# Projection stage of a two-layer transformer block: float32 products turned into three float32r products of split operands

**Profile.** One profiled execution on the slowest core, in us unless ns is written; L12 is line 12 of the kernel. 1 busy time (PEld: TensorE's weight loads), 2 busy tenths in 40 slices (PEclk: granted clock), 3 DMA queues, 4 the chain that ended last, 5 costly groups with the idle time before them and its releaser, 6 DMA issues.

```text
span 2025.6 us, 31440 instructions
## 1 busy us (share of the span) xinstructions
PE 1817.4 (90%) x11960; PEld 1042.6 (51%) x11960; DVE 1352.1 (67%) x1826; ACT 1095.8 (54%) x2066; POOL 301.2 (15%) x246
## 2 busy tenths in 40 slices
PE   6989888888888888887888999999999997999998
PEld 5863333333333333333554555555555545888886
DVE  6878888888888888852665677777777721333333
ACT  3321777777777777774332266666666653333332
POOL 5433000000000000001111264000000001434433
PEclk9995999999999999999899599999999977999999
DMA  6595343334333343001679747474655101112110
GB/s 235 208 276 79 43 60 50 48 48 71 48 48 48 48 56 54 17 7 26 208 244 308 122 91 106 57 109 63 81 69 76 31 9 45 42 42 83 41 42 22
DMA packets 174874, 170.21 MB, mean 84 GB/s; under 512 B 79660, under 2 KB 132284, under 8 KB 172700
## 3 DMA queue, kind: packets, MB, share of 16 engines
q1 hardware_dynamic: 171164, 160.87, 39.6%
q0 software_dynamic: 1648, 5.13, 0.9%
q10 hardware_dynamic: 1936, 2.50, 0.4%
HBM read 95.71 MB, written 71.30 MB: 82 GB/s over the span
## 4 chain that ended last, share of the span: by engine, by line
PE 50%; issue 25%; DVE 9%; ACT 7%; DMA 4%; POOL 4%; ACTq 0%; SPq 0%; POOLq 0%; DVEq 0%
PE a_o_ps L894 13%; PE a_s L869 11%; ACT a_p L740 6%; DVE rmax L770 5%; PE g_down_ps L1720 4%; PE g_up_ps L1681 4%; PE g_gate_ps L1681 4%; PE r_pair_ps L533 3%; PE a_ring L847 2%; PE f_row_ps L1292 2%; PE r_v_ps L520 1%; DMA g_whole<-in_w_gate 1%; PE a_ring L882 1%; PE f_unit_ps L1318 1%; PE g_t_ps L1690 1%
## 5 line engine op out<-in xcount | busy, mean ns | idle before, releaser
L770 DVE TENSOR_REDUCE rmax<-a_ring 128x1 f32<-128x1024 f32 (+6 forms) x864 | 957.6, 1142 | 247.2 <-PE a_ring L818 127.0
L740 ACT ACTIVATE a_p<-a_s 128x512 f32<-128x512 f32 (+1 forms) x1632 | 843.4, 594 | 397.7 <-PE a_s L869 363.7
L894 PE MATMUL a_o_ps<-a_p,v 128*32 128x512 f32 (+3 forms) x3584 | 440.4, 571 | 0.0
L847 PE MATMUL a_ring<-k,q 62*128 62x512 f32 (+3 forms) x896 | 350.0, 469 | 31.9 <-DVE rmax L770 30.2
L869 PE MATMUL a_s<-a_q,a_k 64*128 64x512 f32 (+1 forms) x1088 | 324.4, 396 | 29.3 <-ACT a_p L740 29.3
L869 PE MATMUL a_s<-q,k 64*128 64x512 f32 (+1 forms) x1088 | 322.8, 394 | 29.6 <-ACT a_p L740 27.9
L847 PE MATMUL a_ring<-a_k,a_q 62*128 62x512 f32 (+3 forms) x896 | 323.3, 435 | 25.4 <-DVE rmax L770 23.8
L869 PEld LDWEIGHTS a_s<-a_q,a_k 64*128 64x128 f32 x1088 | 171.2, 193 | 215.8 <-ACT a_p L740 162.7
L869 PEld LDWEIGHTS a_s<-q,k 64*128 64x128 f32 x1088 | 169.0, 189 | 208.6 <-ACT a_p L740 155.7
L847 PEld LDWEIGHTS a_ring<-k,q 62*128 62x128 f32 x896 | 159.4, 204 | 64.6 <-DVE rmax L770 61.4
L847 PEld LDWEIGHTS a_ring<-a_k,a_q 62*128 62x128 f32 x896 | 145.9, 184 | 36.9 <-DVE rmax L770 34.4
(11 more groups left out here) (177 smaller groups left out, 2312.9 us busy)
## 6 DMA issues: line engine op xcount, KB each, us to landing
v<-v_scr SPq DMA_DIRECT2D x64, 256.0 KB, 12.7
q<-q_scr SPq DMA_DIRECT2D x96, 128.0 KB, 7.2
k<-k_scr SPq DMA_DIRECT2D x48, 256.0 KB, 9.1
a_q<-q_scr SPq DMA_DIRECT2D x96, 128.0 KB, 7.3
a_k<-k_scr SPq DMA_DIRECT2D x48, 256.0 KB, 9.3
v_scr<-r_v SPq DMA_DIRECT2D x8, 1024.0 KB, 4.6
q_scr<-r_parts SPq DMA_DIRECT2D x16, 512.0 KB, 4.8
k_scr<-r_parts SPq DMA_DIRECT2D x16, 512.0 KB, 3.5
```

Of the source, the lines that this page charges most:

```text
L740: nc.scalar.activation(probs[j % 2][:, h:h + heads, lo:hi], s_ps[n % SB][:, 0:heads * (hi - lo)].rearrange("p (n w) -> p n w", n=heads), A ...
L770: nc.vector.tensor_reduce(out, scores, AX.X, ALU.max).then_inc(ring_free, 1)
L847: last = nc.tensor.matmul(ps[:, bank, at:at + hi - lo], q[rows, qt // CT, h + i, qt % CT * P:(qt % CT + 1) * P], k[rows, h + i, lo:hi], st ...
L894: last = nc.tensor.matmul(o_ps[h * VW:(h + 1) * VW, lo:CH], va[g % VSETS][:, kt, h, :], probs[j % 2][:, h, lo:CH], start=kt == 0, stop=kt ...
```

**Old kernel.**

| | us |
|---|---|
| median of 3 runs | 2026.2 |
| lowest and highest | 2022.53 and 2027.47 |
| the profiled execution | 2027.41 |
| its span | 2025.6 |

**Reference program.**

```python
x = x + layernorm(attn_ref(layernorm(x), q_w, k_w, v_w, q_b, k_b, v_b, out_w, out_b))
x = x + layernorm(ffn_ref(layernorm(x), ln1_w, ln2_w, Wq, Wk, Wv, Wo, A, B, W_in_base, W_up_base, W_down))

def attn_ref(x, ...):      # rotary embedding, softmax over all keys
    ...
    return out @ out_w.T + out_b

def ffn_ref(hidden, ...):
    x = rmsnorm(hidden, ln1_w)
    attn = attention(x, Wq, Wk, Wv, Wo)          # causal
    mod = 0.1 * tanh(attn @ A)
    h = rmsnorm(hidden, ln2_w)
    gate = silu(h @ W_in_base.T + mod * (h @ A) @ B)
    return hidden + (gate * (h @ W_up_base.T)) @ W_down.T
```

**Modification.** The weights of the projection stage are split once on GpSimd into two float32r parts, and so are the turned attention output and the turned z of each chunk: ScalarE rounds the first part out of PSUM, and VectorE subtracts it from PSUM for the second. Every float32 product of the stage becomes three float32r products (first by first, first by second, second by first). Both parts of z are stored, 512 KB each per chunk, and the feed forward part loads both instead of splitting; its ScalarE and GpSimd splits are gone. The second part of its first chunk is loaded once attention 1 is over.

```diff
--- before.py
+++ after.py
@@ -63,6 +63,7 @@
 AHEAD = 2
 LN_EPS, RMS_EPS = 1e-5, 1e-6
 MOD_SCALE = 0.1
+HALF_PAIRS = ((0, 0), (0, 1), (1, 0))
 MASKED = -1e30
 
 
@@ -91,7 +92,7 @@
         p.v_scr = [nc.dram_tensor(f"v_scr{n}", (B * HALVES, P, CT * H * VW), F32, kind="Internal").ap() for n in range(2)]
         p.att_scr = [nc.dram_tensor(f"att_scr{n}", (GROUPS, S, GD), F32, kind="Internal").ap() for n in range(2)]
         p.u_scr = nc.dram_tensor("u_scr", (B * S, D), F32, kind="Internal").ap()
-        p.zT_scr = nc.dram_tensor("zT_scr", (D, B * S), F32, kind="Internal").ap()
+        p.zT_scr = nc.dram_tensor("zT_scr", (2, D, B * S), F32, kind="Internal").ap()
         p.ident = p.sb("ident", [P, P])
         p.pick = p.sb("pick", [P, 2, P], BF16)
         p.masks = [p.sb(f"mask{n}", [P, 2, P], BF16) for n in range(2)]
...
@@ -965,40 +965,49 @@
 
 
 class ProjectionInputs:
-
+    NAMES = ("out", "q2", "k2", "v2")
 
     def __init__(self, p, lasting):
         def sb(name, shape):
             return p.sb("f_" + name, shape, F32, lasting)
 
         self.p = p
-        self.w = {n: sb(f"w_{n}", [P, KC, D]) for n in ("out", "q2", "k2", "v2")}
+        self.w = [{n: p.sb(f"f_w_{part}_{n}", [P, KC, D], F32R, lasting) for n in self.NAMES} for part in ("hi", "lo")]
         self.ln1, self.obias = sb("ln1", [P, KC]), sb("obias", [P, D])
         self.att = [sb(f"att{h}", [P, CT, D]) for h in range(2)]
-        self.attT = [sb(f"attT{h}", [P, KC, CH]) for h in range(2)]
+        self.attT_hi = [p.sb(f"f_attT_hi{h}", [P, KC, CH], F32R, lasting) for h in range(2)]
         self.y, self.yn, self.u, self.z = ([sb(f"{n}{h}", [P, CT, D]) for h in range(2)] for n in ("y", "yn", "u", "z"))
-        self.zT = [sb(f"zT{h}", [P, KC, CH]) for h in range(2)]
+        self.zT_hi = [p.sb(f"f_zT_hi{h}", [P, KC, CH], F32R, lasting) for h in range(2)]
         self.att_in = [p.sem(f"f_att_in{h}") for h in range(2)]
-        self.loaded, self.scaled = p.sem("f_w_loaded"), p.sem("f_w_scaled")
+        self.loaded, self.split = p.sem("f_w_loaded"), p.sem("f_w_split")
+        self.steps = 0
 
     def prepare(self, pool):
+
         nc, a = self.p.nc, self.p.a
-        for n, t in self.w.items():
-            pool.dma_start(t[:], rows_in(a["w_" + n])).then_inc(self.loaded, 16)
+
+        def step(instruction):
+            self.steps += 1
+            instruction.then_inc(self.split, 1)
+            pool.wait_ge(self.split, self.steps)
+
+        whole = {n: self.z[j // KC][:, j % KC * KC:(j % KC + 1) * KC, :] for j, n in enumerate(self.NAMES)}
+        for n, t in whole.items():
+            pool.dma_start(t, rows_in(a["w_" + n])).then_inc(self.loaded, 16)
         pool.dma_start(self.ln1[:], a["ln1"]).then_inc(self.loaded, 16)
         pool.dma_start(self.obias[:], a["out_bias"]).then_inc(self.loaded, 16)
         pool.wait_ge(self.loaded, 16 * 6)
-        done = 0
-        for name in ("q2", "k2", "v2"):
+        for n, t in whole.items():
             for kc in range(KC):
-                t = self.w[name][:, kc, :]
-                nc.gpsimd.tensor_scalar(t, t, self.ln1[:, kc:kc + 1], None, ALU.mult).then_inc(self.scaled, 1)
-                done += 1
-                pool.wait_ge(self.scaled, done)
+                if n != "out":
+                    step(nc.gpsimd.tensor_scalar(t[:, kc, :], t[:, kc, :], self.ln1[:, kc:kc + 1], None, ALU.mult))
+            hi, lo = (part[n][:] for part in self.w)
+            step(nc.gpsimd.tensor_copy(hi, t))
+            step(nc.gpsimd.tensor_tensor(lo, t, hi.bitcast(F32), ALU.subtract))
 
     def ready(self, eng):
         eng.wait_ge(self.loaded, 16 * 6)
-        eng.wait_ge(self.scaled, 3 * KC)
+        eng.wait_ge(self.split, self.steps)
 
     def load_first(self, sp):
         for h in range(HALVES):
@@ -1021,7 +1030,9 @@
             return p.sem("f_" + name)
 
         w, obias, att, att_in = inputs.w, inputs.obias, inputs.att, inputs.att_in
-        attT, y, yn, u, z, zT = inputs.attT, inputs.y, inputs.yn, inputs.u, inputs.z, inputs.zT
+        y, yn, u, z = inputs.y, inputs.yn, inputs.u, inputs.z
+        attT = [[inputs.attT_hi[h], p.sb(f"f_attT_lo{h}", [P, KC, CH], F32R, ctx)] for h in range(2)]
+        zT = [[inputs.zT_hi[h], p.sb(f"f_zT_lo{h}", [P, KC, CH], F32R, ctx)] for h in range(2)]
         stats = [[sb(f"stats{j}{h}", [P, CT, 6]) for h in range(2)] for j in range(2)]
         mv = [[sb(f"mv{j}{h}", [P, CT, 2]) for h in range(2)] for j in range(2)]
         scaled, square = [sb(f"scaled{h}", [P, CT]) for h in range(2)], [sb(f"square{h}", [P, CT]) for h in range(2)]
@@ -1036,6 +1047,7 @@
 
         v_ones = sem("v_ones")
         att_turned, attT_done, z_turned, zT_done = sem("att_turned"), sem("attT_done"), sem("z_turned"), sem("zT_done")
+        attT_lo_done, zT_lo_done = sem("attT_lo_done"), sem("zT_lo_done")
         yps_done, y_done, yn_done, x1_done = sem("yps_done"), sem("y_done"), sem("yn_done"), sem("x1_done")
         stats_done, mv_done = [sem(f"stats_done{j}") for j in range(2)], [sem(f"mv_done{j}") for j in range(2)]
         sd_done, rstd_done = [sem(f"sd_done{j}") for j in range(3)], [sem(f"rstd_done{j}") for j in range(3)]
@@ -1078,8 +1090,9 @@
                     load(*ahead)
                 wait_apart(p, sp, u_done, CT * (n + 1))
                 sp.dma_start(p.u_scr[bass.ds(n * CH, CH), :].rearrange("(t p) c -> p t c", p=P), u[h][:]).then_inc(u_free[h], 16)
-                wait_apart(p, sp, zT_done, n + 2)
-                sp.dma_start(p.zT_scr[:, bass.ds(n * CH, CH)].rearrange("(k p) t -> p k t", p=P), zT[h][:]).then_inc(zT_free[h], 16)
+                wait_apart(p, sp, zT_lo_done, n + 2)
+                for part in range(2):
+                    sp.dma_start(p.zT_scr[part, :, bass.ds(n * CH, CH)].rearrange("(k p) t -> p k t", p=P), zT[h][part][:].bitcast(F32)).then_inc(zT_free[h], 16)
                 wait_apart(p, sp, v_copied, n + 2)
                 store_v(sp, p.v_scr[1], b, h, vout[h], vout_free[h])
                 for i in range(UC):
@@ -1095,7 +1108,7 @@
                 sp.sem_inc(parts_free[i], 16)
             for h in range(2):
                 sp.sem_inc(u_free[h], 16)
-                sp.sem_inc(zT_free[h], 16)
+                sp.sem_inc(zT_free[h], 32)
                 sp.sem_inc(vout_free[h], 16)
             load(1, 0)
             with sp.Fori(0, B - 2) as b:
@@ -1149,7 +1162,7 @@
 
             def front_copy(b, h):
                 act.wait_ge(att_turned, chunk(b, h) + 1 + AHEAD)
-                nc.scalar.copy(attT[h][:], attT_ps[:]).then_inc(attT_done, 1)
+                nc.scalar.copy(attT[h][0][:], attT_ps[:]).then_inc(attT_done, 1)
 
             def split(b, h, i):
 
@@ -1159,9 +1172,9 @@
                 nc.scalar.copy(parts[i][:, 0, :], unit_ps[k][:]).then_inc(part_done[0], 1)
 
             def step(b, h, norms, front):
-                act.wait_ge(zT_free[h], 16 * (b + 1))
+                act.wait_ge(zT_free[h], 32 * (b + 1))
                 act.wait_ge(z_turned, chunk(b, h) + 1 + AHEAD)
-                nc.scalar.copy(zT[h][:], zT_ps[:]).then_inc(zT_done, 1)
+                nc.scalar.copy(zT[h][0][:], zT_ps[:]).then_inc(zT_done, 1)
                 if norms:
                     root(*norms, 0)
                 if front:
@@ -1238,9 +1251,18 @@
                 dve.wait_ge(part_done[0], n + 1)
                 nc.vector.tensor_tensor(parts[i][:, 1, :], unit_ps[k][:], parts[i][:, 0, :].bitcast(F32), ALU.subtract).then_inc(part_done[1], 1)
 
+            def rest_turned(b, h, ps, to, ready, done):
+                dve.wait_ge(ready, chunk(b, h) + 2)
+                nc.vector.tensor_tensor(to[h][1][:], ps[:], to[h][0][:].bitcast(F32), ALU.subtract).then_inc(done, 1)
+
             def step(b, h, norms, front):
+                dve.wait_ge(zT_free[h], 32 * (b + 1))
+                rest_turned(b, h, zT_ps, zT, zT_done, zT_lo_done)
                 if norms:
                     norm_y(*norms)
+                if front:
+                    rest_turned(*front, attT_ps, attT, attT_done, attT_lo_done)
+                if norms:
                     moments(*norms, 1, lambda tile, t: tile_of(p.x_all, tile), x1_done)
                 n = chunk(b, h)
                 dve.wait_ge(v_done, n + 1)
@@ -1261,9 +1283,12 @@
             dve.sem_inc(yn_done, CT * AHEAD)
             dve.sem_inc(y_done, 1)
             dve.sem_inc(part_done[1], AHEAD)
+            dve.sem_inc(attT_lo_done, 1)
+            dve.sem_inc(zT_lo_done, 1)
             before.buffers(dve)
             inputs.ready(dve)
             for h in range(HALVES):
+                rest_turned(0, h, attT_ps, attT, attT_done, attT_lo_done)
                 take_y(0, h)
             norm_y(0, 0)
             moments(0, 0, 1, lambda tile, t: tile_of(p.x_all, tile), x1_done)
@@ -1283,40 +1308,42 @@
 
             def turn_att(b, h):
                 pe.wait_ge(att_in[h], 16 * NG * (b + 1))
-                pe.wait_ge(attT_done, chunk(b, h) + 1)
```

(69 more changed lines are left out.)

**Forecast.** No engine was taken to bound the projection stage, but a chain of waits turning once per chunk in about 18.07 us. Turns +5, stage end +2, feed forward +1, freer GpSimd 1 us against: +7 us, 2033 us, range 2021 to 2043.

**Effect.** Change in run time: +0.69%.

The changed kernel takes 2040.97 us (median of 6 runs, 2037.52 to 2044.5) against 2026.84 us for the kernel before in the same comparison: a ratio of 1.0069, 95% interval 1.0048 to 1.009. It is slower by 14 us.

The account below looks back on a forecast made before the run.

Parts of the forecast that it names:

- VectorE's two subtractions of 128x1024 per chunk: Projection stage: two more subtractions out of PSUM, each about 1.24 us, about 0.4 us hidden, adding about 2.1 us per chunk.
- The turn: Projection stage, per chunk: 2.1 us added on VectorE against 1.3 us saved on TensorE, +0.8 us, +5 us in seven turns.
- TensorE's part: Projection chain: last unit (1.98 us) and output product (3.47 us) get cheaper, saving 1.3 us per chunk.
- The filling: Start of the projection stage: filling the pipeline comes out even.
- The quarter saved: Projection chain: six float32r passes for eight float32 ones take about a quarter off 1.98 and 3.47 us.
- The end of the stage: Projection stage's end: one more 512 KB store per chunk in the queue ahead of a store of q, about +2 us.
- The feed forward part: Ahead of the turning: TensorE's first wait of 4.5 us becomes a wait for a late 512 KB load, +1 us.
- a freer GpSimd: Set against the added costs: 1 us gained from a freer GpSimd.
- The other outcome named in the prediction: Subtractions hide in VectorE's waits, gains of 1.3 us per chunk and 4.5 us remain: 2015 us; chance of faster 0.17.

**Why the prediction was right in its direction and half in its size.**

The prediction was a slower kernel, by 7 us to 2033 us, in a range of 2021 to 2043 us. Measured were 14 us more, 2040.97 us, inside the range and near its upper end. The steps are judged below in single traces by the eight f_y of the projection stage, the instructions in which VectorE takes the output product of a chunk; a turn is the time from one to the next.

**The main cause: VectorE's two subtractions of 128x1024 per chunk.** With them cut to 8 columns, and as many products, stores and loads as before (the first parts of the operands in the second parts' place), the eighth f_y came 14.2 us earlier (1.1 us of it already at the end of attention 0, 5.2 us in filling, 7.9 us in five turns) and the ratio to the kernel before fell from 1.0069 (1.0048 to 1.009) to 0.9995 (0.9966 to 1.0024). That was the mechanism predicted. Each took 1.19 to 1.24 us, as predicted from f_y's 1.24 us. The Trainium skill, "VectorE: DVE Perf Modes", section "The TRN2 errata — SBUF-src ops pay a fixed extra latency per instruction", gives 120 cycles plus one per element at 0.96 GHz for an operation from PSUM to SBUF; an estimate by that page is 1.19 us, and the trace agrees within 3%, with 1.193 us as the shortest of the eight for z and 1.224 us as their median. The subtraction reads PSUM, so giving it to GpSimd, busy for 15% of the span before, is no remedy: the Trainium skill, "PSUM — Partial Sum Buffer", section "The four PSUM rules", says that GpSimd can't reach PSUM. No run here tried it.

**The turn: the sum was right, its make-up not quite.** Predicted were 2.1 us more on VectorE against 1.3 us less on TensorE, +0.8 us a turn. Measured was +0.79 us (18.14 to 18.92 us), an agreement in part by luck, since both terms were too large. TensorE's part had the right sign: on the chain the last unit went from 1.98 to 1.66 us and the output product from 3.47 to 2.85 us, 0.9 us instead of 1.3 us, and with the subtractions cut to 8 columns the turn was 0.79 us shorter than before. The full subtractions then added 1.57 us (17.35 to 18.92 us) and not 2.1 us. Part of these 1.57 us was not VectorE's own work. The prediction had said of TensorE only that it gets cheaper, and had no term for what it does while it waits. It waited 2.9 to 3.4 us for z's second part where it had waited 0.4 us for z; behind the longer of these waits its clock fell to half, and the product for v took 4.59 us against the 2.85 us of an equal one at full clock. With filler products in the wait the clock stayed full, and every second turn was 18.9 instead of 19.4 us: 0.3 us of the 1.57 us on average, so this part is small.

**The filling: the step that failed.** The prediction said that filling the pipeline comes out even, three subtractions on the chain against TensorE's cheaper products. Measured was +4.3 us from the end of attention 0 to the third f_y, and all of it came between the first f_y and the second, 9.88 us apart instead of 5.49 us. Ahead of the first f_y the sum did come out even (a subtraction of 1.24 us, and an output product of 5.37 us instead of 6.67 us), and so did the way from the second to the third (31.09 us against 31.07 us). But the second output product began 4.36 us behind the first f_y instead of 1.73 us: its subtraction stood on VectorE behind that f_y and its statistics, so a piece of 1.2 us put the product off by 2.6 us. The product then took 5.50 us instead of 3.73 us, 1.8 us more: TensorE had waited 3.5 us ahead of it instead of 1.1 us, and the granted clock was 0.66 from 951 to 961 us instead of 0.95. The quarter saved had been taken from durations at full clock. With the output projection alone in float32 and its subtraction gone, the first two f_y were 5.50 us apart again and the third came 6.7 us earlier. With both subtractions cut to 8 columns the third came 6.3 us earlier, but the first two were still 7.96 us apart, as the small subtraction still stood behind the statistics and the product took 4.64 us. Some of the 4.3 us is chance: with only the second store of z left out, which changes nothing up to there, the two products took 4.47 and 4.64 us, and filling was 1.9 us shorter than in the changed kernel.

**The end of the stage: right in size by luck.** Predicted were 2 us for one more store per chunk in a full queue. The path from the eighth f_y to the last output of attention 1 grew by 2.2 us, but only 0.8 us of it lie ahead of the first score, and one dip of the clock inside attention 1, which the trace of the kernel before does not have, put its outputs off by 2.1 us. With the second store left out the first score came 2.5 us earlier (0.9 us of it already at the eighth f_y) and the first output 5.7 us earlier, and the ratio was 1.0033 (1.0001 to 1.0066). That is likely a second cause of some microseconds, but not shown, as its interval overlaps that of the changed kernel. With the subtractions cut to 8 columns, leaving the store out as well changed nothing that can be measured, 1.0002 (0.9977 to 1.0026) against 0.9995. How large the store's share of the 14 us is stays open.

**The feed forward part: right.** Predicted was +1 us for a late load in place of the 4.5 us wait for GpSimd. TensorE's wait ahead of the first turning became 5.5 us, and the path to the same product grew by 0.2 us. The 1 us set against it for a freer GpSimd had no row behind it and can't be seen: the rest of the part took the same time in both traces. TensorE had been busy for all of the 100 us from 1800 to 1900 us in the kernel before, and the removed splits had been off its path.

**What became of the gain.** With the subtractions cut to 8 columns the projection stage's last f_y came 5.2 us earlier than in the kernel before, so cheaper products do shorten it. Even then the whole kernel took no less time that could be measured: in that run's trace the first output of attention 1 was back at 1161.5 us, where the kernel before has it (1161.7 us). With the second store left out as well it came at 1156.8 us, 5 us ahead, and yet that kernel's time was the same too (ratio 1.0002). The other outcome named in the prediction, 2015 us if the subtractions hide, did not come even with them nearly gone.

**The last 3 us.** The traces hold 11.3 us of the 14. The rest lies between the profiled executions and the medians; none of the kernels changed attention 1, and single executions of one kernel differed by more than that.

**What to carry to other kernels.**

Where products are made of split operands, price the split as carefully as the products, and ask which engine's chain it joins and what it stands behind there: here 2.4 us of VectorE per chunk stood against 0.9 us on the chain of TensorE. In a stage like this one, whose chain runs through VectorE, look first for a place where VectorE waits that can take the subtraction; no run here tried another place. And a saving on TensorE read from rows at full clock may not hold once TensorE waits longer than it did; look at the granted clock of the stretch behind each new wait.

**What the runs showed of the hardware.**

- The clock fell behind waits ahead of the product for v in some turns and not in others, and the wait's length alone does not tell which: in the changed kernel 3.38 us of idle time were followed by 4.59 us of product and 2.93 us by a stretch at 1.00, while with the output projection in float32 2.93 us were followed by 4.59 us as well. The Trainium skill, "TensorE: Matmul & The Clock Gate", section "What's actually happening", says that the throttled clock is the default state and activity releases it; the run with filler products agrees, with 1.00 from 1003 to 1053 us.
- At half clock 24 float32r products of 256 columns take 5.4 to 5.5 us, and at full clock 2.85 us; 16 float32 records of the same columns 6.42 us (partly at full clock) and 3.47 us. The float32r products gained more where the product for v was on the chain behind a long wait: 2.65 us a turn under the full subtractions (21.57 to 18.92 us), against 0.79 us with these cut to 8 columns (18.14 to 17.35 us).
- In attention 1, ahead of its last 50 us, the clock of the changed kernel dipped once without a wait of TensorE of over 0.8 us that the profile shows there, and the outputs, 9.1 us later than in the kernel before ahead of the dip, were 11.2 us later behind it. Its trace, with the busy time of PE, PEld, DVE, ACT and POOL, then the granted clock, the DMA share and GB/s:

```profile
1325.00:1335.00 10.00, 9.17 (x92) 5.51 (x86) 7.41 (x12) 6.03 (x12) 0.00 (x0) 0.91 1.07 114
1335.00:1340.00 5.00, 4.84 (x25) 2.52 (x24) 2.30 (x5) 1.31 (x3) 0.00 (x0) 0.50 1.13 178
1340.00:1345.00 5.00, 5.00 (x46) 2.56 (x44) 3.54 (x4) 3.38 (x8) 0.00 (x0) 1.00 0.81 213
```

  The trace of the kernel before has no such dip, that with subtractions of 8 columns and both stores two, at other places. The executions of this last kernel range over 2006 to 2035 us, the shortest with a mean clock of 0.965 and the others with 0.946 to 0.955. That such dips make this range is not shown, and what sets them off was not tried.
